# A mixture-of-experts layer: rows scattered to their experts in five batches, results scattered back

## The diff under test

Tokens are routed in batches of 4, 4, 4, 4 and 3 tiles. When a batch is routed, GpSimd scatters each of its rows four times into `x_dram`, to the place that the expert and the rank give; a row carries the number of its pick and its weight beside its 128 values. Rows that fill an expert's last half tile are written by SyncE and ScalarE. Expert tiles are then loaded by SyncE with plain transfers, ScalarE multiplies the result by the row's weight, and GpSimd scatters the results to `y_dram` by pick. The combination loads the four results of a token side by side, and GpSimd and VectorE add them. The mixing weights for the second biases are computed behind the dispatch, registers are loaded eight numbers at a time, the ring has eight buffers, and loops over tiles are written out. In attention the copy `xs` goes; the value matmuls read `xnT` directly, twice as many at half the width, in another place of the order.

```diff
-RING = 6
+RING = 8
+BATCHES = (0, 4, 8, 12, 16, TILES)
+LARGEST = 4
+CAP = TILES * P
+FILL = EXPERTS * CAP
+PICKED = T * PICKS
+NOWHERE = 1 << 30
+ROW = D + 2
+GOT = 4
+AT_ONCE = 8
...
-        xn_dram = nc.dram_tensor("xn_dram", [TP, D], F32, kind="Internal").ap()
-        y_dram = nc.dram_tensor("y_dram", [SLOTS, D], F32, kind="Internal").ap()
+        x_dram = nc.dram_tensor("x_dram", [FILL + HALF, ROW], F32, kind="Internal").ap()
+        y_dram = nc.dram_tensor("y_dram", [PICKED, D], F32, kind="Internal").ap()
...
+        def numbers(eng, table, first, n, largest):
+            _, v = nc.values_load_multi_w_load_instructions(
+                table[0:1, first:first + n], engines=(eng.engine,), min_val=0, max_val=largest,
+                skip_runtime_bounds_check_because="VectorE bounds what it writes to the table")
+            return v
+        def fill_rows(eng, e0, e1):
+            for e in range(e0, e1):
+                if (e - e0) % AT_ONCE == 0:
+                    first = numbers(eng, fill_base, e, AT_ONCE, FILL - HALF)
+                eng.dma_start(x_dram[ds(first[(e - e0) % AT_ONCE], HALF)], fill[:, :]).then_inc(S["filled"], 16)
+        def scatters_to(r):
             return -(-(EXPERT_TILES - r) // RING)
...
+            sp.wait_ge(S["counts_known"], 1)
+            fill_rows(sp, 0, EXPERTS // 2)
+            sp.wait_ge(S["tiles_known"], 1)
+            sp.wait_ge(S["spare_filled"], 16)
+            sp.wait_ge(S["filled"], 16 * EXPERTS)
+            for b in (len(batches) - 2, len(batches) - 1):
+                sp.wait_ge(dispatched[b % 2], 16 * sent(b))
+            for j in range(EXPERT_TILES):
+                slot = j % RING
+                if j >= RING:
+                    sp.wait_ge(y_scattered[slot], j // RING * 16)
+                if j % (AT_ONCE // 2) == 0:
+                    n = min(AT_ONCE, (EXPERT_TILES - j) * 2)
+                    first = numbers(sp, tile_base, j * 2, n, FILL)
+                for x in range(2):
+                    row = first[j % (AT_ONCE // 2) * 2 + x]
+                    sp.dma_start(xg[x * HALF:(x + 1) * HALF, slot], x_dram[ds(row, HALF)]).then_inc(x_got[slot], 16)
+            for r in range(RING):
+                sp.wait_ge(y_scattered[r], 16 * scatters_to(r))
             rows = out.rearrange("b s d -> (b s) d")
...
+            picks = y_dram.rearrange("(t k) d -> t k d", k=PICKS)
+            def load_y(i):
+                n = P if i < TILES - 1 else LAST
+                sp.dma_start(y_got[0:n, i % GOT], picks[i * P:i * P + n]).then_inc(y_loaded[i % GOT], 16)
+            for i in range(GOT):
+                load_y(i)
+            for i in range(TILES):
+                n = P if i < TILES - 1 else LAST
+                sp.wait_ge(S["acc_done"], i + 1)
+                sp.dma_start(rows[i * P:i * P + n], acc[0:n, i % 2]).then_inc(out_stored[i % 2], 16)
+                if i + GOT < TILES:
+                    sp.wait_ge(S["pair_added"], i + 1)
+                    load_y(i + GOT)
...
+            def dispatch(b):
+                i0, i1 = batches[b]
+                if b >= 2:
+                    pool.wait_ge(dispatched[b % 2], 16 * sent(b - 2))
+                g.iota(rows4[:, b % 2, 0:i1 - i0, :, D].bitcast(I32), pattern=[[P * PICKS, i1 - i0], [1, PICKS]],
+                       base=i0 * P * PICKS, channel_multiplier=PICKS).then_inc(S["ids_placed"], 1)
+                pool.wait_ge(S["ids_placed"], b + 1)
+                pool.wait_ge(S["slots_ready"], b + 1)
+                for i in range(i0, i1):
+                    n = P if i < TILES - 1 else LAST
+                    for k in range(PICKS):
+                        g.indirect_dma_start(x_dram, bass.IndirectOffsetOnAxis(pos_i[0:n, i, k:k + 1], 0),
+                                             rows4[0:n, b % 2, i - i0, k], None).then_inc(dispatched[b % 2], 16)
+            for b in range(len(batches)):
+                dispatch(b)
...
+            for a, out_ in ((0, call), (1, c_prod)):
+                ins = g.tensor_tensor(out_, oh1[a].unsqueeze(3).to_broadcast([P, TILES, NG, NE]),
+                                      c_part[:, :, a].unsqueeze(2).to_broadcast([P, TILES, NG, NE]), ALU.mult)
+            link(ins)
+            g.tensor_tensor(call, call, c_prod, ALU.add).then_inc(S["c_ready"], 1)
...
+                pool.wait_ge(S["y_done"], j + 1)
+                g.indirect_dma_start(y_dram, bass.IndirectOffsetOnAxis(xg[:, slot, D:D + 1].bitcast(I32), 0),
+                                     y_sb[:, slot], None, bounds_check=PICKED - 1, oob_is_err=False
+                                     ).then_inc(y_scattered[slot], 16)
             for i in range(TILES):
-                r = i % FETCHED
-                if i >= FETCHED:
-                    pool.wait_ge(S["acc_done"], i - FETCHED + 1)
-                for k in range(PICKS):
-                    g.indirect_dma_start(y_got[:, r, k], None, y_dram,
-                                         bass.IndirectOffsetOnAxis(pos_i[:, i, k:k + 1], 0)).then_inc(y_fetched[r], 16)
+                pool.wait_ge(y_loaded[i % GOT], 16 * (i // GOT + 1))
+                if i >= 2:
+                    pool.wait_ge(S["acc_done"], i - 1)
+                n = P if i < TILES - 1 else LAST
+                g.tensor_tensor(y_pair[0:n, i % 2], y_got[0:n, i % GOT, 0:2], y_got[0:n, i % GOT, 2:4], ALU.add
+                                ).then_inc(S["pair_added"], 1)
+                pool.wait_ge(S["pair_added"], i + 1)
+                g.tensor_tensor(y_sum[0:n, i % 2], y_pair[0:n, i % 2, 0], y_pair[0:n, i % 2, 1], ALU.add
+                                ).then_inc(S["sum_added"], 1)
...
+            act.wait_ge(S["counts_known"], 1)
+            fill_rows(act, EXPERTS // 2, EXPERTS)
             act.wait_ge(S["tiles_known"], 1)
...
+                    s.activation(y_sb[:, k % RING], bank[4 + k % 2][:, 0:D], ACT.Copy,
+                                 scale=xg[:, k % RING, D + 1:D + 2]).then_inc(S["y_done"], 1)
...
+                if 2 <= p < PAIRS + 2:
+                    pe.wait_ge(S["pT_done"], p)
+                if 1 <= p < PAIRS + 1:
+                    for a in range(2):
+                        for o in range(2):
+                            last = t.matmul(bank[2][o * WIDE:(o + 1) * WIDE, a * D:(a + 1) * D], tokens(p - 1, a),
+                                            wp[:, C_V:C_V + D], start=True, stop=True)
+                    last.then_inc(S["v_mm"], 1)
+                if p < PAIRS:
...
+            for b, (i0, i1) in enumerate(batches):
+                n = i1 - i0
+                rows(i0, i1)
+                pe.wait_ge(S["mask_ready"], b + 1)
...
+            t.matmul(bank[5][:, 0:EXPERTS], ones_b[:, :], carry[:, (len(batches) - 1) % 2], start=True, stop=True
                      ).then_inc(S["totals_mm"], 1)
...
+                        if b >= 2 and i - 1 == i0:
+                            dve.wait_ge(dispatched[b % 2], 16 * sent(b - 2))
+                        v.tensor_scalar(rows4[:, b % 2, i - 1 - i0, :, 0:D],
+                                        h_tok[:, i - 1].unsqueeze(1).to_broadcast([P, PICKS, D]),
+                                        moments[:, q, 0:1], rstd2[:, q:q + 1], ALU.subtract, ALU.mult
+                                        ).then_inc(S["xn_rowed"], 1)
...
+            def route(b, i0, i1):
+                n = i1 - i0
+                dve.wait_ge(S["logit_done"], i1)
...
+                top2(l1, n, best[:, 0, 0, 0:n], best[:, 0, 1, 0:n], hot1[0], hot1[1], lowest[:, 0, 0, 0:n], lowest[:, 0, 1, 0:n])
+                for a in range(2):
+                    link(v.tensor_tensor(pr, l2, hot1[a].unsqueeze(3).to_broadcast([P, n, NG, NE]), ALU.mult))
+                    link(v.tensor_reduce(se[:, :, a], pr.rearrange("p i g e -> p i e g"), AX.X, ALU.add))
...
+                link(v.tensor_tensor(tx, hot2[0], hot2[1], ALU.add))
...
+                if b == 0:
+                    dve.wait_ge(S["tables_made"], 1)
+                link(v.tensor_tensor_scan(seen_sum.rearrange("p e i -> p (e i)"), not_first.rearrange("p e i -> p (e i)"),
+                                          seen.rearrange("p e i -> p (e i)"), 0.0, ALU.mult, ALU.add))
+                v.tensor_tensor(carry[:, b % 2], carry[:, (b - 1) % 2], seen_sum[:, :, n - 1], ALU.add
+                                ).then_inc(S["mask_ready"], 1)
...
+                link(v.tensor_scalar(den, egap, 1.0, None, ALU.add))
...
+                if i1 == TILES:
+                    dve.wait_ge(S["totals_mm"], 1)
+                    v.scalar_tensor_tensor(out=fill_base, in0=expert_no[0:1, :], scalar=float(CAP), in1=bank[5][0:1, 0:EXPERTS],
+                                           op0=ALU.mult, op1=ALU.add).then_inc(S["counts_known"], 1)
+                dve.wait_ge(S["rank_mm"], b + 1)
+                rank = bank[6][:, 0:n * EXPERTS].rearrange("p (i g e) -> p i g e", g=NG, e=NE)
+                for a in range(2):
```

(193 more changed lines are left out.)

479 lines of the change are left out of this document (129 added, 350 removed).

## The program it belongs to

```python
def _L0_ffn_ref(x, g1, g2, W1, b1, W2, b2):
    logits1 = xt @ g1
    v1, i1 = jax.lax.top_k(logits1, TOP_K_L1)
    w1 = jax.nn.softmax(v1.astype(jnp.float32), axis=-1).astype(x.dtype)
    c1 = jnp.sum(jax.nn.one_hot(i1, G, dtype=x.dtype) * w1[..., None], axis=1)
    logits2 = jnp.einsum('td,gde->tge', xt, g2)
    v2, i2 = jax.lax.top_k(logits2, TOP_K_L2)
    w2 = jax.nn.softmax(v2.astype(jnp.float32), axis=-1).astype(x.dtype)
    c2 = jnp.sum(jax.nn.one_hot(i2, E, dtype=x.dtype) * w2[..., None], axis=2)
    h = jax.nn.relu(jnp.einsum('td,gedh->tgeh', xt, W1) + b1)
    y = jnp.einsum('tgeh,gehd->tged', h, W2) + b2
    group_out = jnp.einsum('tged,tge->tgd', y, c2)
    out = jnp.einsum('tgd,tg->td', group_out, c1)
    return out.reshape(B, S, d)
...
h = _L0_tok_ref(x, L0_tok_w, L0_tok_b, 16)
h = jnp.concatenate([jnp.broadcast_to(cls_tok, (h.shape[0], 1, h.shape[2])), h], axis=1)
h = h + _L0_attn_ref(_layernorm(h, axis=-1), L0_attn_Wq, L0_attn_Wk, L0_attn_Wv, L0_attn_Wb, L0_attn_mixing, L0_attn_Wd, L0_attn_bd)
h = h + _L0_ffn_ref(_layernorm(h, axis=-1), L0_ffn_g1, L0_ffn_g2, L0_ffn_W1, L0_ffn_b1, L0_ffn_W2, L0_ffn_b2)
```

## The kernel as it stood

| | us |
|---|---|
| median of 3 runs (lowest to highest) | 500.82 (500.7 to 501.34) |
| profiled execution's own time | 501.14 |
| its span | 499.4 |
| TensorE busy | 341.5 (68%) |
| VectorE busy | 319.4 (64%) |
| GpSimd busy | 291.2 (58%) |
| ScalarE busy | 207.8 (42%) |
| chain that ended last: GpSimd, TensorE, issue, VectorE | 37%, 30%, 13%, 11% of the span |

### Profiler output for the unedited kernel

One profiled execution on the slowest core, in us unless ns is written; L12 is line 12 of the kernel. 1 busy time (PEld: TensorE's weight loads), 2 busy tenths in 40 slices (PEclk: granted clock), 3 DMA queues, 4 the chain that ended last, 5 costly groups with the idle time before them and its releaser, 6 DMA issues.

```text
span 499.4 us, 13152 instructions
## 1 busy us (share of the span) xinstructions
PE 341.5 (68%) x4073; PEld 236.9 (47%) x4073; DVE 319.4 (64%) x905; ACT 207.8 (42%) x771; POOL 291.2 (58%) x346
## 2 busy tenths in 40 slices
PE   3999789999967800525799999999999631222210
PEld 2666357777744500113577777777776421111100
DVE  0244457677747689996599999999998323323232
ACT  1334356666646610035366666666665411010100
POOL 5075785556502250701777777777775177777773
PEclk9999999999985555555699999999999855555555
DMA  8800019667620100000333333433369322222221
GB/s 320 293 16 5 3 45 367 225 200 233 215 87 26 54 22 0 0 0 0 68 94 95 95 95 92 94 91 92 93 86 71 62 63 63 62 66 63 67 67 40
DMA packets 34374, 46.52 MB, mean 93 GB/s; under 512 B 7440, under 2 KB 26064, under 8 KB 34352
## 3 DMA queue, kind: packets, MB, share of 16 engines
q1 hardware_dynamic: 28528, 34.30, 21.2%
q0 software_dynamic: 5824, 11.94, 12.6%
HBM read 36.70 MB, written 9.52 MB: 93 GB/s over the span
## 4 chain that ended last, share of the span: by engine, by line
POOL 37%; PE 30%; issue 13%; DVE 11%; ACT 4%; DMA 3%; POOLq 0%; DVEq 0%; ACTq 0%
POOL arena L560 21%; POOL arena L571 14%; PE bank L729 5%; PE bank L773 3%; PE bank L788 3%; PE bank L793 3%; DMA arena<-xn_dram,arena 3%; PE bank L807 2%; PE bank L825 2%; PE bank L781 1%; PE bank L777 1%; PE bank L801 1%; PE bank L886 1%; DVE arena L1111 1%; DVE arena L1061 1%
## 5 line engine op out<-in xcount | busy, mean ns | idle before, releaser
L560 POOL DMA_INDIRECT arena<-xn_dram,arena x106 | 115.3, 1088 | 54.2 <-issue 31.4
L684 ACT ACTIVATE arena<-bank,arena 128x64 f32<-128x64 f32 x318 | 76.7, 312 | 65.6 <-PE bank L886 65.6
L1159 DVE COPY arena<-w 128x514 f32 x212 | 97.1, 498 | 0.3 <-issue 0.3
L571 POOL DMA_INDIRECT arena<-y_dram,arena x76 | 72.3, 952 | 37.2 <-issue 22.9
L886 PE MATMUL bank<-arena 128*64 128x64 f32 x1696 | 74.0, 231 | 2.2 <-DVE arena L1159 0.2
L886 PEld LDWEIGHTS bank<-arena 128*64 128x64 f32 x1696 | 59.2, 140 | 22.0 <-DVE arena L1159 20.6
L1182 DVE SCALAR_TENSOR_TENSOR arena<-arena 128x128 f32<-128x128 f32 x76 | 27.0, 356 | 63.2 <-DMA arena<-y_dram,arena 56.6
L896 PE MATMUL bank<-arena 128*64 128x128 f32 x848 | 65.7, 275 | 0.4 <-ACT arena L684 0.4
L913 PE MATMUL bank<-b,arena 64*128 64x128 f32 x38 | 14.6, 485 | 62.8 <-DVE arena L1177 61.7
L896 PEld LDWEIGHTS bank<-arena 128*64 128x64 f32 x848 | 45.6, 139 | 0.6 <-ACT arena L684 0.6
L1153 DVE COPY arena<-bank 128x128 f32<-128x128 f32 x106 | 31.0, 292 | 17.4 <-PE bank L879 10.5
(11 more groups left out here) (170 smaller groups left out, 621.5 us busy)
## 6 DMA issues: line engine op xcount, KB each, us to landing
w<-w_in SPq DMA_DIRECT2D x32, 514.0 KB, 4.2
w<-patches_in SPq DMA_DIRECT2D x8, 864.0 KB, 5.7
y_dram<-arena SPq DMA_DIRECT2D x106, 64.0 KB, 1.6
arena<-xn_dram,arena POOLq DMA_INDIRECT x106, 2.8
arena<-y_dram,arena POOLq DMA_INDIRECT x76, 2.5
out<-arena SPq DMA_DIRECT2D x18, 64.0 KB, 1.7
xn_dram<-hT SPq DMA_DIRECT2D x3, 320.0 KB, 2.5
wp<-small_in SPq DMA_DIRECT2D x1, 385.0 KB, 3.0
```

Of the source, the lines that this page charges most:

```text
L560: g.indirect_dma_start(xg[:, slot], None, xn_dram, bass.IndirectOffsetOnAxis(slot_token[:, j:j + 1], 0)).then_inc(gathered[slot], 16)
L571: g.indirect_dma_start(y_got[:, r, k], None, y_dram, bass.IndirectOffsetOnAxis(pos_i[:, i, k:k + 1], 0)).then_inc(y_fetched[r], 16)
L684: last = s.activation(hidT[:, before, half, x * HALF:(x + 1) * HALF], bank[2 + before][:, col:col + HALF], ACT.Relu, bias=w_now[:, (slot - ...
L1159: last = v.tensor_copy(w_now[:, slot % 3, x], w[:, ds(e[x] * W_COLS, W_COLS)])
```

## On the chip

The edit cost 2.5% of the run time.

The changed kernel took 513.09 us (median of 4 runs, 510.14 to 516.27), the kernel before beside it 500.76 us: a ratio of 1.0246, with a 95% interval of 1.0166 to 1.0326. The ratios further down are also to the kernel before, run beside each variant. The profiled execution took 515.62 us, one of the slower two of the four; its span is 513.9 us.

What follows compares the result with a forecast made beforehand. The prediction took GpSimd, issuing indirect transfers one after the other, as the bound: 501 − 64 (combination) + 37 (ahead of the experts) + 3 (experts) = 477 us, 8 times in 10 between 456 and 506 us.

Steps and rivals of the forecast that it cites:

- Attention was taken as neutral: Attention: the edits there were taken as neutral, with no term in the sum.
- The combination was forecast at 40 us: Combination: loads four deep, two adds each on GpSimd and VectorE, about 1.5 us a tile, some 40 us; minus 64 us.
- Rows, routing and dispatch were forecast at 125 us: Ahead of the experts: first batch, 76 scatters and landing, experts starting after 125 us instead of 88; plus 37 us.
- 22 were forecast: First batch: about 9 us of rows and 13 us of VectorE operations, so the first scatter starts 22 us after attention.
- the later batches would hide behind the scatters: Dispatch: 76 scatters at 1.25 to 1.38 us hide the later batches but take 100 us.
- the upper end of the forecast: Dispatch: each of the 76 scatters was put at 1.25 to 1.38 us.
- then come 106 at 1.38 us: Expert stage: 106 result scatters follow the 10 us of bias weights; with the pipeline's fill 162 us, plus 3 us.
- GpSimd is the bound: Where the change acts, GpSimd was taken to set the pace with its indirect transfers, 1.25 to 1.38 us each.
- SyncE loads the tiles plainly: Expert stage: SyncE's plain loads run while the 106 gathers become scatters behind the experts; no time was given.
- The register loads in eights don't help while GpSimd is the bound: Register loads, eight numbers at a time: no gain was forecast as long as GpSimd set the pace.
- The rival that was named: Routing: small VectorE operations make each batch 30 us, 169 us instead of 88, 521 us in all; slower had chance 0.15.

## Review

### Why the prediction was wrong

The main cause of the measured outcome: in the expert stage the pace passed from GpSimd to SyncE. Each tile needs two plain loads from SyncE, 0.65 us apart, and a share of a register load, where SyncE before issued one store a tile. With a ring of eight buffers a tile takes 1.70 us; with sixteen buffers and otherwise the same kernel 1.59 us, all of it SyncE's queue without a wait (506.6 us); with 24 of the 212 loads issued by ScalarE besides, at the same bytes, 1.44 us (490.2 us). At the 1.70 us the stage takes 196 us instead of 159. With the 41.5 us that rows, routing and dispatch take longer, that is more than the 64.5 us that the combination gained.

- Attention was taken as neutral, and was: it ends at 148.5 us instead of 148.
- The combination was forecast at 40 us instead of 104.4, and took 39.9. Plain loads four deep and four adds a tile do what 76 indirect transfers one after the other did.
- Rows, routing and dispatch were forecast at 125 us instead of 88, and took about 130. The first scatter starts at 174.46 us, 26 us after attention (22 were forecast), the last ends at 276.96 us, and GpSimd passes the wait for their landing at 278.9. So most of the 5 us lie in the first batch. That the later batches would hide behind the scatters held only nearly: a batch takes VectorE 22.4 us and GpSimd's 16 scatters about 20.3, and GpSimd waits some 6 us in all for the four later batches; the scatters themselves were cheaper than the upper end of the forecast (1.27 us each in most batches).
- The failed step is the expert stage, "then come 106 at 1.38 us", together with "GpSimd is the bound". GpSimd can do it: its scatter takes 1.00 us and some 0.3 of issue. But the loads ("SyncE loads the tiles plainly") were given no price, and they need 1.44 us of SyncE a tile at the least. 105 x (1.70 - 1.38) = 34 us, of the 36 us between the forecast of 477 and the measured 513.1.
- Of these 0.32 us a tile the trace with sixteen buffers gives 0.11 to the ring of eight (by the times of the whole kernels 0.05). Another 0.20 belong to SyncE's issue: sixteen buffers and one load a tile, the second half's rows left out, took 1.39 us a tile and 484.8 us. There TensorE's matmuls are the bound, so the forecast's 1.38 us had TensorE close behind it.
- The loops that the change writes out were given no price either. By the trace 14 loads of the kernel after took 0.80 to 1.82 us instead of 0.47, 10.9 us together, and each overlaps with a transfer of 16 KB of program code, of which the expert stage has 20 instead of 2. No run kept the loops, so this share isn't shown by an experiment.
- "The register loads in eights don't help while GpSimd is the bound" had its condition wrong: GpSimd wasn't the bound. With two numbers to a load on SyncE alone the kernel took 543.4 us instead of 513.1.
- The prediction gave no price to the rows that fill the last half tiles. By the trace they weren't quite hidden: ScalarE issues its 32, some 0.65 us apart, until 282.2 us, they land at 283.5, and SyncE's first load starts at 284.36, some 5 us after GpSimd had passed the wait for the scatters. GpSimd has the bias weights done at 289.7 us and then waits 4.1 us for the first result, so up to 4 us lie there; this was read from the trace, not tried.

The rival that was named, a slow chain of small VectorE operations at 30 us a batch, did not come in that size: a batch takes 22.4 us (158.46 to 180.83 us from one batch's first routing operation to the next). It is still slower than a batch's scatters, by the 6 us above.

Open is whether the reading of program code is what makes a load occupy SyncE for over 1 us instead of 0.47 now and then, as the times suggest. With sixteen buffers these loads are 0.13 us of the 1.59 us a tile, nearly all that SyncE's usual issues do not explain.

### What to carry to other kernels

When work leaves the engine that bounds a stage, price what takes its place on the queue that receives it: issues per tile times the time from issue to issue, register loads included, with the trace's own numbers. A queue that shows no busy time in the profile can still be the bound; the chain and the wait for the loaded tile show it. And a ring is long enough only if its buffers times the pace cover the whole round, landing of the results included; here eight held a tile at 1.48 us even with one load instead of two, and sixteen let it go to 1.39. Last, look in the trace at what written-out loops add: code that is read during the stage.

### What the runs showed of the hardware

- A load of 64 rows at an address from registers kept SyncE for 0.47 us and came every 0.65 us; the result store of the kernel before, from 128 partitions and also at an address from a register, kept it for 0.33 us. Which property of the transfer makes the difference wasn't tried.
- Some loads kept SyncE for up to 1.82 us in the kernel after. All 14 over 0.6 us overlap with a transfer of 16 KB of program code and end 0.37 to 0.40 us after its end. That one causes the other wasn't tried.
- A register load's time does not grow with its numbers one by one. On SyncE it took 0.48 us for two numbers and 0.53 us for eight, but 0.31 us for the four of the stage's last load; on VectorE 0.60 us for eight; on ScalarE 0.29 us for one. The Trainium skill, "DMA: Bandwidth & Descriptors", section "Latency and other measured facts", gives such a load a floor of about 600 ns, amortized by unrolling. These times of SyncE and ScalarE are below that floor and VectorE's is at it; ScalarE's four loads of eight numbers ahead of the experts took 0.60 to 0.78 us.
- GpSimd's indirect scatter costs about as much as its gather (means of 0.98 and 1.00 us against 0.95 and 1.09, with 0.30 of issue where it doesn't wait), while at one place of the chain 3.79 us pass between the end of a result scatter's issue and the use of its landing.
